# A first stage with another layout of its loads, the weights on ScalarE's queue, and another order of its work

### Which function is being tuned?

```python
h = jnp.maximum(_layernorm(x, axis=-1), 0.0)          # x: 4096 x 256, f32
HQ = h @ W_Q                                          # W_*: 256 x 256
HK = h @ W_K
scores = jnp.einsum('nd,md->nm', HQ, HK)
scores = scores * A * (1 / sqrt(256))                 # A = adj: 4096 x 4096
attn = softmax(scores, axis=1)
out = x + attn @ (h @ W_V)
```

### What was edited?

Row b\*128+p of a group of x now goes to partition p as its block b, so a partition's 4 KB of a group come as four runs of 1 KB in place of one of 4 KB (in place of one of 2 KB for each half of group 0, two of 1 KB). The weights' rows are split the same way, (c p) in place of (p c). The transpositions then read 128 neighbouring f32 and write 128 neighbouring f32, where they read every second and wrote every fourth (every second for the halves). The three weights are loaded from ScalarE's queue, ahead of its other instructions, and not from SyncE's between the groups of x. The instructions of the first stage stand in another order on TensorE, ScalarE and VectorE, and `keep_busy` has 41 matmuls in place of 47.

```diff
-    x_groups = x.rearrange("(g p b) d -> g p b d", p=P, b=BPC)
-    x_halves = x.rearrange("(h p b) d -> h p b d", p=P, b=BPC // 2)
+    x_groups = x.rearrange("(g b p) d -> g p b d", p=P, b=BPC)
...
-            sp.dma_start(x_rows[:, 0, 0:HALF], x_halves[0]).then_inc(x_first_loaded, 16)
-            sp.dma_start(x_rows[:, 0, HALF:BPC], x_halves[1]).then_inc(x_loaded[0], 16)
-            load_weight(0, w_v)
+            sp.dma_start(x_rows[:, 0, 0:HALF], x_groups[0][:, 0:HALF]).then_inc(x_first_loaded, 16)
+            sp.dma_start(x_rows[:, 0, HALF:BPC], x_groups[0][:, HALF:BPC]).then_inc(x_loaded[0], 16)
             for g in range(1, GROUPS):
                 sp.dma_start(x_rows[:, g], x_groups[g]).then_inc(x_loaded[g], 16)
-                if g == 1:
-                    load_weight(1, w_q)
-                    load_weight(2, w_k)
...
-                        last = nc.tensor.transpose(h_keys(g)[:, d, :, b], x_columns[:, g, b, :, d], ident[:])
+                        last = nc.tensor.transpose(h_bank(g)[:, d, b * P:(b + 1) * P],
+                                                   x_rows[:, g, b, d * P:(d + 1) * P], ident[:])
...
             pe.wait_ge(ident_ready, P // LANES)
+            transpose_half(0)
             spread_max(0)
+            transpose_half(1)
+            keep_busy(bank_d, 4)
+            transpose_weights()
             keep_busy(bank_d, 10)
-            transpose_half(0)
-            transpose_weights()
-            transpose_half(1)
-            keep_busy(bank_d, 7)
             weight_product()
+            project_v(0, range(HALF))
             transpose_h(1)
-            keep_busy(ps_o[:, 0, :], 2)
             spread_max(1)
-            project_v(0, range(HALF))
             project_v(0, range(HALF, BPC))
             transpose_h(2)
             pe.wait_ge(m_ready, 1)
             g_tile(0, 0, ps_s[:, 0, BANK:PAIR])
-            keep_busy(bank_a, 4)
+            keep_busy(bank_a, 3)
             project_v(1)
+            first_chunk(0)
             transpose_h(3)
-            first_chunk(0)
+            first_chunk(1)
             project_v(2)
-            first_chunk(1)
             transpose_h(4)
...
+            for n, w in ((0, w_v), (1, w_q), (2, w_k)):
+                act.dma_start(w_in[:, n, :, :], w.rearrange("(c p) n -> p c n", p=P)).then_inc(w_loaded[n], 16)
             act.wait_ge(eps_ready, 1)
             nc.scalar.activation(table_warm[:, 0:1], ln_eps[:], ACT.Sqrt)
...
             identity()
             stats_half(0)
             stats_half(1)
+            rstd_half(0)
+            rstd_half(1)
             dve.wait_ge(w_loaded[0], 16)
             largest(0, w_in[:, 0])
-            rstd_half(0)
-            rstd_half(1)
             weight_scale(0)
             stats(1)
             h_low_half(0)
             rstd_of(1)
             stats(2)
             stats(3)
+            rstd_of(2)
+            rstd_of(3)
             dve.wait_ge(m_product, 1)
             largest(1, m_product_out)
-            rstd_of(2)
             h_low_half(1)
             weight_scale(1)
             h_low(1)
-            rstd_of(3)
             low_product()
             v_low(0)
...
```

More of the change, by code:

```diff
@@ L230, in gnn_layer @@
         w_max_rows = (ps_s[:, 0, BANK:BANK + P], ps_s[:, 0, BANK + P:BANK + 2 * P])
-        x_columns = x_rows.rearrange("p g b (n d) -> p g b n d", d=DC)
-        def h_keys(g):
-            return h_bank(g).rearrange("p d (n b) -> p d n b", b=BPC)
         def h_half(k):
@@ L266, in load_adj @@
                              adj[bass.ds(row, P), q * PAIR:(q + 1) * PAIR]).then_inc(adj_loaded[j % ABUFS][q], 16)
-            def load_weight(n, w):
-                sp.dma_start(w_in[:, n, :, :], w.rearrange("(p c) n -> p c n", p=P)).then_inc(w_loaded[n], 16)
-            sp.dma_start(x_rows[:, 0, 0:HALF], x_halves[0]).then_inc(x_first_loaded, 16)
-            sp.dma_start(x_rows[:, 0, HALF:BPC], x_halves[1]).then_inc(x_loaded[0], 16)
-            load_weight(0, w_v)
+            sp.dma_start(x_rows[:, 0, 0:HALF], x_groups[0][:, 0:HALF]).then_inc(x_first_loaded, 16)
+            sp.dma_start(x_rows[:, 0, HALF:BPC], x_groups[0][:, HALF:BPC]).then_inc(x_loaded[0], 16)
             for g in range(1, GROUPS):
                 sp.dma_start(x_rows[:, g], x_groups[g]).then_inc(x_loaded[g], 16)
-                if g == 1:
-                    load_weight(1, w_q)
-                    load_weight(2, w_k)
                 if g == 5:
@@ L494, in transpose_half @@
                 pe.wait_ge((norm_first, norm_ready)[k], 1)
-                keys = h_half(k).rearrange("p d (n b) -> p d n b", b=HALF)
                 for d in range(DC):
                     for b in range(HALF):
-                        last = nc.tensor.transpose(keys[:, d, :, b], x_columns[:, 0, k * HALF + b, :, d], ident[:])
+                        last = nc.tensor.transpose(h_half(k)[:, d, b * P:(b + 1) * P],
+                                                   x_rows[:, 0, k * HALF + b, d * P:(d + 1) * P], ident[:])
                 last.then_inc((ht_first_full, ht_full)[k], 1)
@@ L678, in _ @@
             first_chunk(3)
+            first_chunk(4)
+            transpose_h(6)
             project_v(4)
-            transpose_h(6)
-            first_chunk(4)
             first_chunk(5)
@@ L689, in _ @@
             g_tile(0, 2, ps_g[:, 0, :])
-            score_chunk(1, 0)
-            score_chunk(1, 1)
             project_v(6)
-            for s in range(2, 5):
+            for s in range(6):
                 score_chunk(1, s)
             project_v(7)
-            for s in range(5, CH):
+            for s in range(6, CH):
                 score_chunk(1, s)
@@ L916, in _ @@
             h_high_half(0)
+            h_high_half(1)
             std_of(1)
@@ L922, in _ @@
             normalise(1)
-            h_high_half(1)
             std_of(2)
             std_of(3)
+            normalise(2)
             h_high(1)
-            normalise(2)
             high_product()
             v_high(0)
+            g_high(0, 0, ps_s[:, 0, BANK:PAIR])
+            h_high(2)
             normalise(3)
-            h_high(2)
+            v_high(1)
             std_of(4)
-            g_high(0, 0, ps_s[:, 0, BANK:PAIR])
-            v_high(1)
-            normalise(4)
             h_high(3)
             std_of(5)
+            normalise(4)
             v_high(2)
@@ L941, in _ @@
             normalise(5)
+            normalise(6)
+            h_high(5)
             v_high(3)
-            h_high(5)
             std_of(7)
-            normalise(6)
+            h_high(6)
             normalise(7)
-            h_high(6)
             v_high(4)
@@ L950, in _ @@
             h_high(7)
+            v_high(5)
             g_high(0, 1, ps_g[:, 1, :])
-            v_high(5)
             def bias_of(i, j):
@@ L1016, in _ @@
             high_parts(0, 0, 0)
+            g_high(0, 2, ps_g[:, 0, :])
             exp_pair(0, 0, 1)
@@ L1021, in _ @@
             high_parts(0, 0, 2)
+            v_high(7)
             exp_pair(0, 0, 3)
-            v_high(7)
-            g_high(0, 2, ps_g[:, 0, :])
             high_parts(0, 0, 3)
@@ L1359, in _ @@
             stats(4)
+            g_low(0, 0, ps_s[:, 0, BANK:PAIR])
             h_low(2)
-            g_low(0, 0, ps_s[:, 0, BANK:PAIR])
+            stats(5)
+            v_low(1)
             rstd_of(4)
-            v_low(1)
-            stats(5)
             h_low(3)
             stats(6)
+            rstd_of(5)
             v_low(2)
-            rstd_of(5)
+            rstd_of(6)
             h_low(4)
+            scale_pair(0, 0)
             stats(7)
-            rstd_of(6)
+            h_low(5)
             v_low(3)
             rstd_of(7)
-            h_low(5)
-            scale_pair(0, 0)
+            h_low(6)
             scale_pair(0, 1)
-            h_low(6)
             v_low(4)
-            score_scales()
             scale_pair(0, 2)
             h_low(7)
+            score_scales()
+            v_low(5)
+            scale_pair(0, 3)
             g_low(0, 1, ps_g[:, 1, :])
-            scale_pair(0, 3)
-            v_low(5)
             def result(i, j):
@@ L1411, in result @@
                                                op1=ALU.add).then_inc(out_ready, 1)
+            low_parts(0, 0, 0)
             scale_pair(1, 0)
-            low_parts(0, 0, 0)
             low_parts(0, 0, 1)
@@ L1418, in _ @@
             scale_pair(1, 1)
+            g_low(0, 2, ps_g[:, 0, :])
             low_parts(0, 0, 2)
-            g_low(0, 2, ps_g[:, 0, :])
+            scale_pair(1, 2)
             v_low(7)
-            scale_pair(1, 2)
             low_parts(0, 0, 3)
```

### What does the profiler show before the change?

The page is one execution under the profiler, slowest core; times in us unless marked ns, Lnnn a source line. Parts: engine busy times, 40 slices in busy tenths (PEclk is TensorE's granted clock), DMA queues, the critical chain, the costliest instruction groups (busy, mean ns, idle before and its releaser), DMA issues. The chain is left out here.

```text
span 699.9 us, 12242 instructions
## 1 busy us (share of the span) xinstructions
PE 691.4 (99%) x3985; PEld 390.3 (56%) x3985; DVE 498.1 (71%) x1029; ACT 428.0 (61%) x663; POOL 151.2 (22%) x158
## 2 busy tenths in 40 slices
PE   8999999999999999999999999999999999999997
PEld 6775545555555555555555555555555555555556
DVE  7978556676776777677777767777676777777791
ACT  6866514766574667666565675567557665657680
POOL 2999860302002020301102030200303020020000
PEclk9999999999999999999999999999999999999999
DMA  8927966999999999999999999999999999999597
GB/s 329 360 94 146 204 139 136 215 211 222 221 216 237 211 216 227 224 225 212 230 216 223 223 231 214 230 212 226 230 214 230 204 224 227 232 223 168 111 191 150
DMA packets 295640, 147.92 MB, mean 211 GB/s; under 512 B 269504, under 2 KB 277696, under 8 KB 295616
## 3 DMA queue, kind: packets, MB, share of 16 engines
q1 hardware_dynamic: 295616, 147.62, 98.4%
HBM read 76.28 MB, written 4.19 MB: 115 GB/s over the span
## 5 line engine op out<-in xcount | busy, mean ns | idle before, releaser
L638 PE MATMUL ps_o<-v_hl,parts_t 128*128 128x512 f16 x960 | 324.7, 379 | 0.0
L640 PE MATMUL ps_o<-v_hl,parts_t 128*128 128x256 f16 x960 | 261.7, 273 | 0.0
L1283 DVE TENSOR_TENSOR parts<-prob,parts 128x1024 f16<-128x1024 f32 x119 | 152.6, 1282 | 107.0 <-ACT parts L978 106.9
L968 ACT ACTIVATE prob<-prob,exp_bias,exp_scale 128x1024 f32<-128x1024 f32 x128 | 158.7, 1240 | 1.1
L638 PEld LDWEIGHTS ps_o<-v_hl,parts_t 128*128 128x128 f16 x960 | 93.9, 98 | 111.8 <-DMA parts_t<-parts 0.3
L978 ACT CAST parts<-prob 128x1024 f16<-128x1024 f32 x120 | 125.6, 1046 | 30.6 <-DMA parts_t<-parts 28.8
L1234 DVE CUSTOM_DVE_ANT_0 prob<-ps_s,prob,p_max 128x512 f32<-128x512 f32 x154 | 115.1, 747 | 27.2 <-issue 20.2
L1012 ACT COPY ps_s<-ps_s 128x512 f32<-128x512 f32 x56 | 31.9, 570 | 155.5 <-DVE p_max L1234 150.7
L640 PEld LDWEIGHTS ps_o<-v_hl,parts_t 128*128 128x128 f16 x960 | 93.9, 98 | 34.3
L401 POOL TENSOR_TENSOR gf<-gf 128x128 f32<-128x128 f32 x14 | 12.8, 914 | 449.4 <-ACT gf L986 449.4
L579 PE MATMUL ps_s<-ht_hi,ga 128*128 128x512 f16 x168 | 63.7, 379 | 0.6 <-DVE p_max L1221 0.3
(11 more groups left out here) (161 smaller groups left out, 893.4 us busy)
## 6 DMA issues: line engine op xcount, KB each, us to landing
prob<-in_adj_dram SPq DMA_DIRECT2D x128, 512.0 KB, 4.6
x_out<-in_x_dram SPq DMA_DIRECT2D x32, 128.0 KB, 4.2
out_dram<-x_out SPq DMA_DIRECT2D x32, 128.0 KB, 4.4
prob<-in_x_dram SPq DMA_DIRECT2D x7, 512.0 KB, 8.5
parts_t<-parts SPq DMA_TRANSPOSE x120, 5.5
prob<-in_x_dram SPq DMA_DIRECT2D x2, 256.0 KB, 2.8
w_in<-in_L_gnn_W_V_dram SPq DMA_DIRECT2D x1, 256.0 KB, 5.5
w_in<-in_L_gnn_W_Q_dram SPq DMA_DIRECT2D x1, 256.0 KB, 6.5
```

The source lines that it names most:

```text
L638: nc.tensor.matmul(ps_o[:, j % 2, :], parts_t[:, q, 0, col, :], v_hl[:, m, :], start=(m == 0), stop=False)
L640: last = nc.tensor.matmul(ps_o[:, j % 2, 0:D], parts_t[:, q, 1, col, :], v_hl[:, m, 0:D], start=False, stop=(m == TILES - 1))
L968: nc.scalar.activation(v, v, ACT.Exp, bias=exp_bias[:, j % 2:j % 2 + 1], scale=exp_scale[:, 0:1], accum_out=p_sum[:, j % UNROLL, q:q + 1]) ...
L1283: nc.vector.tensor_tensor(parts[:, q % 2, 1, :], prob[:, j % ABUFS, q * PAIR:(q + 1) * PAIR], parts[:, q % 2, 0, :], ALU.subtract).then_in ...
```

### How fast was the old version?

| | |
|---|---|
| device time, median of 3 runs | 703.01 us (702.59 to 703.07) |
| profiled execution: time | 701.85 us |
| profiled execution: span | 699.9 us |
| PE busy | 691.4 us (99%) |
| DVE busy | 498.1 us (71%) |
| ACT busy | 428.0 us (61%) |
| POOL busy | 151.2 us (22%) |
| granted TensorE clock, all 40 slices | 9 tenths or more |

### What was expected?

The prediction took TensorE to bound the kernel: 0.4 us from an earlier start plus 0.5, 0.1 and 0.2 us from shorter work made 1.2 us, leaving 701.8 us, range 700.3 to 703.4 us.

### Faster or slower?

New time over old: 1.0027, so close to no change.

| | before | after |
|---|---|---|
| device time, median of 21 runs each | 701.85 us | 703.44 us |
| ratio, with its 95% interval | | 1.0027 (1.0021 to 1.0033) |
| profiled execution: time, span | 701.85, 699.9 us | 703.44, 701.2 us |
| M ready: TensorE starts the first tile of G | 19.93 us | 20.97 us |
| first product with the values starts | 67.38 us | 67.69 us |

A forecast was written before the change was run, and what follows sets the result against it.

The forecast's parts named there:

- TensorE bounds the kernel, so only an earlier start of its unbroken work or less of it can pay.: Whole kernel: TensorE is busy 29.21 of the 30 us from 10 to 40 us and 99% of the whole span.
- The weights land one or two us earlier.: First stage: on their own queue the weights land one or two us sooner; VectorE had idled 1.90 us for W_V.
- The first normalisation no longer waits for them, 0.4 us are kept at M.: First 10 us: reciprocals of the first halves no longer stand behind W_V; 0.4 us of the gain is kept.
- the sentence on the slower case: First stage: shared DMA engines and 1 KB runs start groups 0 to 3's statistics over 1 us late; 704.5 us, chance 0.08.
- Reciprocals ahead of the maximum of the product lose part of it again.: VectorE before the weights' product maximum at 14.88 us: statistics of groups 1 to 3 and group 3's reciprocals lose most gain.
- Shorter transpositions 0.5, one matmul less 0.1, fewer waits 0.2 us.: TensorE's busy part: contiguous transpositions over some seven groups 0.5 us, one keep_busy matmul less 0.1, reordering perhaps 0.2.
- Runs of 1 KB may be slower, but there is slack.: Loads of x: 1 KB runs may be slower, but the groups have slack behind TensorE's work; no size given.
- the 1.2 us of the sum: Whole kernel: gain of 0.4 + 0.5 + 0.1 + 0.2 = 1.2 us, which leaves 701.8 us.

### Why was the prediction wrong?

The main cause is the move of the weights to ScalarE's queue together with the new order, which makes the first halves of x the head of the longest chain. With the second queue in use from the start, the halves' statistics started at 4.38 and 5.80 us in place of 3.42 and 4.31. With the weights put back on SyncE's queue alone, every mark from the maximum of W_V to the first product with the values came 1.30 us sooner, and the kernel took 0.9991 (0.9982 to 1.0000) of the time before in place of 1.0027. With the weights on ScalarE's queue and the old order kept, the time was 1.0005 (0.9994 to 1.0015) with the new layout and 1.0004 (0.9992 to 1.0016) with the old one: as far as these runs tell, the queue costs only in the new order.

How the queue delays the halves is shown in part. In the first 5 us the weights took 0.37 of the 0.88 MB moved. But by 3 us SyncE's queue had moved 0.11 MB in place of 0.34, while the weights had got 0.01 MB; so the delay begins ahead of the sharing. Every kernel that issued the weights from ScalarE's queue by 0.9 us had this shortfall (0.09 to 0.15 MB by 3 us), and every one that didn't had 0.24 to 0.34 MB. Its reason stays open.

- **"TensorE bounds the kernel, so only an earlier start of its unbroken work or less of it can pay."** Right up to 674 us: from 67 us on its marks keep their distance but for one wait. In the last 26 us the chain that ends last runs over VectorE, SyncE's issues and the transpositions by DMA.
- **"The weights land one or two us earlier."** Right by itself: W_V landed in 4.0 us from an issue at 0.72 us, where VectorE had waited for it until 7.14 us. It needed no second queue to be in time, though: with the weights on SyncE's queue, the new layout and the new order, VectorE took its maximum at 6.11 us without a wait.
- **"The first normalisation no longer waits for them, 0.4 us are kept at M."** This is the step that failed. It counted what the weights gain on a queue of their own and not what the halves lose to them, although the halves' statistics head the chain in the new order. The term was a loss of 1.04 us and not a gain of 0.4 (M ready at 20.97 and not 19.93 us). With the queue put back it was a gain of 0.26 us (19.67). That the delay could happen was in the sentence on the slower case, with the mechanism nearly as it came (the halves 0.96 and 1.49 us late, the groups behind them 0.75 us, on a full VectorE), but it got a chance of 0.08. The runs of 1 KB, which that sentence blamed too, gave at most 0.23 us of the delay.
- **"Reciprocals ahead of the maximum of the product lose part of it again."** Right, and larger than thought: it named those of group 3, but those of group 2 were moved ahead too, and together they put the maximum 1.17 us later. With only the old order put back, and the halves as late as ever, the maximum of the product came at 14.32 us and not 16.80, and M 1.60 us sooner.
- **"Shorter transpositions 0.5, one matmul less 0.1, fewer waits 0.2 us."** Right in the sum. From M to the first product it took 46.72 us in place of 47.45, 0.73 us less. With the layout alone put back it took 47.18 us, so the layout gives 0.46 us in the new order; in the old order it gave 0.14 us (47.31 in place of 47.45), so the parts don't simply add up.
- **"Runs of 1 KB may be slower, but there is slack."** Right. From 8 to 12 us the DMA engines moved 349 GB/s in place of 410, yet the kernel with that layout and the weights on SyncE's queue had the lowest ratio of all measured.

With the queue undone, the first product is 0.99 us sooner than before, against the 1.2 us of the sum. So the sum was nearly right there for a kernel without the move of the queue; of the time, the medians show 0.6 us (701.36 and 701.96 us), with an interval that reaches to nothing.

The starting time was off as well. The forecast of 701.8 us was 1.2 us less than 703.01, the median of three runs; over 21 runs the kernel before had 701.85 us. What can be compared is the change: forecast 1.2 us faster, measured 1.6 us slower.

What stays open: at the first product the changed kernel is only 0.31 us late, and its median is 1.6 us higher. In the profiled execution 0.66 us more come in one step at 163.59 us, around a wait of 0.45 us for a transposition by DMA, and the rest behind 674 us. Waits of that kind came in other kernels as well, in the fastest too (1.38 us at 679.92 us in the one with the queue put back), so the change isn't shown to cause them. The wait near 680 us was 1.34 us in the changed kernel and 0.58 us before, but it is off the chain that ends last: from the start of the last product with the transposed parts (673.78 us before, 674.76 us after) to the end it is 26.1 and 26.4 us. Two explanations were tried. That a second queue in use costs 1 us by itself: with one harmless load on it, the kernel before took 1.0003 (0.9991 to 1.0014), which gives no support; the kernel with the weights' queue put back took 1.0005 (0.9995 to 1.0016) with that load and 0.9991 (0.9982 to 1.0000) without it, which leaves room for it. That the clock's fall is the loss: filling part of the gap kept the clock up from 8 to 16 us and left the ratio at 1.0029. Still, 17 of 21 executions of the changed kernel had a mean clock below 1.000, with a median of 703.49 us, and the four others 702.68 us; that is a difference between few executions, not a cause shown.

### What carries over to other kernels?

Here a second DMA queue moved no more bytes (0.88 MB in the first 5 us in place of 0.95), and the loads lost their place in the line. Before a load is moved to one, name the load that would have been served ahead of it, and ask what waits for that one; if both are on the path, put them on one queue in the order of need. And when several parts of a change are made together, look for the part whose gain the order of instructions turns round: here the queue won 0.63 us at the first product in the old order and layout, and lost 1.30 us in the new ones.

### What did the runs show of the hardware?

- **The second queue cuts both ways.** W_V issued at 1.74 us behind two halves on one queue was there by 6.11 us; issued at 1.74 us on the other queue, beside groups of x issued after it, it was waited for until 8.02 us. The Trainium skill (DMA: Bandwidth & Descriptors, "Queues, rings and completion order") says that each DMA engine goes round robin between the queues that have work for it, and the trace agrees in so far as both queues moved bytes side by side. The shares weren't equal: from 4.0 to 6.5 us, while W_V was waited for, the second queue moved 0.17 MB and the first 0.44 MB.
- **Loads on a second queue can slow the first before their own bytes move.** By 3 us SyncE's queue had moved 0.11 MB with the weights issued from ScalarE's queue at 0.72 us, and 0.26 MB with them issued there at 1.74 us; ScalarE's had moved 0.01 MB and nothing.
- **Runs of 1 KB moved 349 GB/s, runs of 4 KB 410 GB/s**, both from 8 to 12 us with the DMA engines at work throughout; with the old layout put back it was 410 again.
- **ScalarE's DMA issues don't wait for its table load, but the table load waits for them**: placed behind it they went out at 0.86 us during a load that ran from 0.72 to 2.00; placed ahead of it they pushed it from 0.72 to 2.29 us.
- **Gaps in TensorE's work behind its first 4 to 5 us of matmuls were in some executions followed by a stretch at 1.2 GHz** (granted clock 0.50). In the profiled executions that was so for gaps of 1.71, 2.45 and 2.59 us, and not for gaps of 1.05, 1.43, 1.47 and 1.90 us. What decides beside the length isn't shown.
- **Transpositions that read every second f32 and write every fourth** take 0.95 us for eight, contiguous ones 0.87 us.
